# Attention of a four-part program: two of four batches projected inside the loop of units

### What is the reference?

```python
x = x + _L0_attn_a_ref(_layernorm(x, axis=-1), Wq, bq, Wk, bk, Wv, bv, Wo, bo)   # 16 heads of 8 channels, causal
x = x + _L0_ffn_ref(_layernorm(x, axis=-1), W1, W2, Wr)                          # 8 experts, 2 for each token
x = x + _L0_attn_b_ref(_layernorm(x, axis=-1), ...)
x = x + _L0_ffn_ref(_layernorm(x, axis=-1), W1, W2, Wr)
```

### What does the change do?

Batches 0 and 1 are projected ahead of the loop. Batches 2 and 3 are normalized and transposed there, into buffers that lie in the space of the expert weights, which are loaded from unit 6 on. Their projections, rotations and splits are spread over units 0 to 2 and the start of unit 3, by tables: `PREP_AT` for PE and DVE, `RESTS` for DVE, `PARTS_ACT` for ACT, `AHEAD_OF_MASKS` and `BEHIND_MASKS` for POOL. The five parts of `turns.angles` move to units 3 to 7. The output bias is added in units 0 to 2. SP issues the stores of the parts, batches 2 and 3 at the start of its units 2 and 4. ACT issues the seven loads of `turns.load`, which SP issued before. The query and key weights have a semaphore of their own, and x of batches 2 and 3 and the constants are loaded behind all projection weights. An ACT instruction early on takes the square root of a constant.

```diff
+        PREP_AT = {2: [(0, 0), (0, 1), (0, 3), (0, 4), (1, 0)], 3: [(1, 1), (1, 3), (2, 0), (2, 1), (2, 3)]}
+        PREP = {at: (b, r) for b, rounds in PREP_AT.items() for r, at in enumerate(rounds)}
+        RESTS = {(0, 4): (2, 0), (1, 3): (2, 1), (2, 2): (3, 0), (3, 0): (3, 1)}
+        PARTS_ACT = {(0, 3): ("first", 2, 0), (1, 0): ("second", 2, 0), (1, 2): ("first", 2, 1), (1, 4): ("second", 2, 1),
+                     (2, 1): ("first", 3, 0), (2, 3): ("second", 3, 0), (2, 4): ("first", 3, 1), (3, 1): ("second", 3, 1)}
+        AHEAD_OF_MASKS = {0: [("sums", 2, 0)], 2: [("third", 2, 1), ("sums", 3, 1)], 3: [("third", 3, 1)]}
+        BEHIND_MASKS = {0: [("sums", 2, 1), ("third", 2, 0), ("bias", 0, 0)], 1: [("sums", 3, 0), ("bias", 1, 0), ("bias", 2, 0)],
+                        2: [("third", 3, 0), ("bias", 3, 0)]}
+        ANGLES_FROM = 3
...
             transposed(0)
+            pe.wait_ge(s_wqk, 16)
+            pe.wait_ge(s_xc, 1)
+            for r in range(2):
+                project(0, r, ps[:, 2 + r, :])
+            transposed(1)
+            for r in range(2, 4):
+                project(0, r, ps[:, 2 + r, :])
             pe.wait_ge(s_wqkv, 16 * len(WQKV))
...
+            project(1, 4, ps[:, 7, :])
+            pe.wait_ge(s_rot, 8)
+            unread(5, 8)
+            transposed(2)
+            transposed(3)
...
+                    if j % 2 and (u, k) in PREP:
+                        bank_m_read(used)
+                        b, r = PREP[u, k]
+                        project(b, r, bankM)
+                        used = ("rotated", 4 * b + r) if r < 4 else ("values", b)
...
+                    if j % 2 and at in PREP:
+                        b, r = PREP[at]
+                        if r < 4:
+                            rotate(b, r, bankM)
+                        else:
+                            values(b, bankM)
+                    if j % 2 and at in RESTS:
+                        rests(*RESTS[at])
...
+            act.activation(warm[:, :], c["eps"][:, :], ACT.Sqrt)
...
             deviations(0)
             copy_xnT(0)
+            turns.load(act)
             deviations(1)
...
+                prepare(BEHIND_MASKS.get(u, ()))
+                if 0 <= u - ANGLES_FROM < turns.PARTS:
+                    turns.angles(pool, u - ANGLES_FROM, angle_temp, bias_temp)
...
+            store_parts(0)
+            sp.wait_ge(s_store[0], 64)
+            load_hats(0)
+            load_hats(1)
+            store_parts(1)
+            load_hats(2)
...
+                if u in (2, 4):
+                    store_parts(2 if u == 2 else 3)
                 if u + 1 < UNITS:
                     max_row(u + 1)
```

More of the change, by code:

```diff
@@ L757, in attention @@
         idle = Carver(router.rows[:, :, :, :].rearrange("p k t o -> p (k t o)"))
+        idle.take(2 * GT * ROW)
+        bias_temp = [idle.take(TOK)[0:3, :] for k in range(2)]
+        idle.take((NT + GT) * ROW - 2 * GT * ROW - 2 * TOK)
         angle_temp = idle.take(4 * (TPB + 1) * NF)
-        bias_temp = [idle.take(TOK)[0:3, :] for k in range(2)]
         early, late_q, late_k = Carver(vall[:, :, :].rearrange("p t d -> p (t d)")), \
@@ L890, in bank_m_read @@
                 what, n = use
-                pe.wait_ge(*{"rows": (s_mc, n + 1), "tail": (s_tc, n + 1), "transposes": (router.s_tc, n + 1),
+                pe.wait_ge(*{"rows": (s_mc, n + 1), "rotated": (s_rot, n + 1), "values": (s_v, n + 1),
+                             "tail": (s_tc, n + 1), "transposes": (router.s_tc, n + 1),
                              "logits": (router.s_lgc, n + 1), "ranks": (router.s_slot, n + 1)}[what])
@@ L1115, in _ @@
             dve.wait_ge(s_wqkv, 16 * len(WQKV))
-            rotate(0)
-            values(0)
+            for m in range(4):
+                rotate(0, m, ps[:, 2 + m, :])
+            values(0, ps[:, 6, :])
+            rests(0, 0)
+            rests(0, 1)
+            for m in range(4):
+                rotate(1, m, ps[:, 2 + m, :])
+            values(1, ps[:, 7, :])
             moments(2)
-            rests(0)
+            moments(3)
+            constants_bf()
+            rests(1, 0)
             normalize(2)
-            rotate(1)
-            values(1)
-            moments(3)
-            rests(1)
+            rests(1, 1)
             normalize(3)
-            rotate(2)
-            values(2)
-            constants_bf()
-            rests(2)
-            rotate(3)
-            values(3)
-            rests(3)
             router.start(dve)
@@ L1258, in o_copy @@
                 act.wait_ge(s_pv, u + 1)
+                if u < 4:
+                    act.wait_ge(s_rot, 4 * (B - 1) + u + 1)
                 if u >= 5:
@@ L1285, in _ @@
             turns.importance_exponentials(act)
-            for b in (2, 3):
+            for b in range(2):
                 act.wait_ge(s_store[b], 64)
@@ L1296, in _ @@
                         rows_copy(u + 1)
+                    if j % 2 and at in PARTS_ACT:
+                        which, b, k = PARTS_ACT[at]
+                        {"first": first_part, "second": second_part}[which](b, k)
                     if j % 2 and at in TAIL and TAIL[at][1] >= 4:
@@ L1344, in _ @@
             pool.memset(vext[:, :, :, DH:DH + 1], 1.0).then_inc(s_fill, 1)
-            for b in range(B):
-                sums(b)
-                third_parts(b)
-            pool.wait_ge(s_wo, 32)
-            pool.wait_ge(s_xn, NT)
-            for b in range(B):
-                xb = x[:, b * TPB:(b + 1) * TPB, :]
-                pool.tensor_tensor(xb, xb, bc(w["bo"][:, :], TPB, 1), ALU.add).then_inc(s_bo, 1)
+            for b in range(2):
+                for step in (sums, third_part):
+                    for k in range(2):
+                        step(b, k)
             pool.wait_ge(s_const, 16 * (len(consts) - 1))
@@ L1361, in _ @@
             for u in range(UNITS):
+                prepare(AHEAD_OF_MASKS.get(u, ()))
                 if u in (6, 10, 14):
```

233 lines of the change are left out of this document (110 added, 123 removed).

### What did one profiled run look like?

The page is one execution under the profiler, slowest core; times in us unless marked ns, Lnnn a source line. Parts: engine busy times, 40 slices in busy tenths (PEclk is TensorE's granted clock), DMA queues, the critical chain, the costliest instruction groups (busy, mean ns, idle before and its releaser), DMA issues. The chain is left out here.

```text
span 602.9 us, 12218 instructions
## 1 busy us (share of the span) xinstructions
PE 503.5 (84%) x3527; PEld 351.6 (58%) x3528; DVE 384.3 (64%) x1284; ACT 239.4 (40%) x488; POOL 317.8 (53%) x372
## 2 busy tenths in 40 slices
PE   2998999989989976876998497899987948778990
PEld 1444554545545435866998243644565637778990
DVE  3787978887897775751546657641496675634454
ACT  1232677757676842331444332201012314334440
POOL 1447258944266575474454667045152667764542
PEclk9998999999999987997999599799997997999996
DMA  7067113224322114443446100000000113222254
GB/s 198 26 187 236 42 56 101 81 77 125 102 71 64 46 37 114 113 112 89 109 116 174 45 0 0 1 1 1 0 1 0 32 39 81 85 81 71 72 157 118
DMA packets 46536, 46.11 MB, mean 76 GB/s; under 512 B 8677, under 2 KB 39968, under 8 KB 46336
## 3 DMA queue, kind: packets, MB, share of 16 engines
q1 hardware_dynamic: 36128, 30.57, 18.7%
q0 software_dynamic: 4544, 9.35, 4.6%
q10 hardware_dynamic: 5808, 5.51, 2.9%
HBM read 31.68 MB, written 15.12 MB: 78 GB/s over the span
## 5 line engine op out<-in xcount | busy, mean ns | idle before, releaser
L1294 ACT ACTIVATE store<-ps 128x512 f32<-128x512 f32 x160 | 90.6, 595 | 43.7 <-PE ps L855 43.3
L1071 DVE TENSOR_REDUCE at_mx<-ps 128x1 f32<-128x512 f32 (+1 forms) x128 | 73.0, 615 | 14.6 <-PE ps L842 14.2
L473 POOL DMA_INDIRECT expert_rows<-r_rows,r_sloti x64 | 62.7, 979 | 33.9 <-DVE r_sloti L311 17.2
L840 PE MATMUL ps<-at_hats 72*128 72x512 bf16 (+3 forms) x256 | 68.5, 305 | 5.3 <-DVE at_mx L1071 3.5
L1376 POOL TENSOR_SCALAR_AFFINE_SELECT store<-store 128x512 f32<-128x512 f32 x64 | 38.8, 634 | 44.5 <-ACT store L1294 44.4
L659 POOL DMA_INDIRECT expert_results<-at_vall x39 | 38.4, 983 | 45.0 <-DVE at_vall L601 36.5
L855 PE MATMUL ps<-at_hats 74*128 74x512 bf16 (+3 forms) x256 | 60.3, 299 | 1.1 <-DMA at_hats<-at_mT 1.1
L659 POOL DMA_INDIRECT expert_results<-store x39 | 38.1, 978 | 33.2 <-DVE store L601 26.7
L842 PE MATMUL ps<-c_mask_q_bf,c_ident_bf 128*128 128x128 bf16 x256 | 50.1, 221 | 0.0
L872 PE MATMUL ps<-store,at_vext 128*32 128x128 f32 (+3 forms) x512 | 48.7, 458 | 1.3 <-ACT at_oT_more L1261 1.3
L633 PE MATMUL ps<-at_vall,at_hats 128*128 128x128 f32 x312 | 44.8, 291 | 3.5 <-issue 2.0
(11 more groups left out here) (313 smaller groups left out, 1041.7 us busy)
## 6 DMA issues: line engine op xcount, KB each, us to landing
at_hats<-parts SPq DMA_DIRECT2D x48, 96.0 KB
at_hats<-parts SPq DMA_DIRECT2D x16, 288.0 KB
moe_w<-moe_w_dram SPq DMA_DIRECT2D x8, 512.0 KB, 4.4
store<-ssm_tables_dram SPq DMA_DIRECT2D x35, 86.0 KB
at_vall<-expert_rows SPq DMA_DIRECT2D x39, 64.5 KB, 1.9
store<-expert_rows SPq DMA_DIRECT2D x39, 64.5 KB
sm_gates<-expert_results SPq DMA_DIRECT2D x8, 256.0 KB, 3.2
parts<-store ACTq DMA_DIRECT2D x12, 128.0 KB
```

What stands on the lines that cost most here:

```text
L473: pool.indirect_dma_start(self.xs_dram[:, :], bass.IndirectOffsetOnAxis(self.sloti[:, n, k:k + 1], 0), self.rows[:, k, n, :], None).then_i ...
L840: pe.matmul(bankA(n)[:, col:col + (t + 1) * P], hatq[0:MROW, slot, h, t * P:(t + 1) * P], hatk[0:MROW, slot, h, 0:(t + 1) * P], start=True ...
L1071: m = dve.tensor_reduce(mx[:, u % 2, t, h:h + 1], bankA(n)[:, 0:(t + 1) * P], AX.X, ALU.max)
L1294: act.activation(pt[:, u % 2, j // 2, S * (j % 2):S * (j % 2 + 1)], bankB(n), ACT.Exp).then_inc(s_e, 1)
```

### What were the times without the change?

| | us |
|---|---|
| median of 3 runs (604.91 to 608.40) | 605.39 |
| the profiled execution | 604.65 |
| its span, first to last instruction | 602.9 |
| PE busy (share of the span) | 503.5 (84%) |
| DVE busy | 384.3 (64%) |
| POOL busy | 317.8 (53%) |
| ACT busy | 239.4 (40%) |
| mean granted TensorE clock, share of full | 0.941 |

### What happened to the run time?

The edit saved 1.1% of the run time.

The changed kernel takes 602.29 us (median of 16 runs, 593.58 to 610.39) where the kernel before takes 605.46 (16 runs, 600.64 to 609.74). The ratio is 0.989, with a 95% interval of 0.9855 to 0.9925. The two traced executions, 605.27 and 604.65 us, differ by 0.6 us the other way.

What follows compares the result with a forecast made beforehand. DVE was taken to bound the prologue and unit 0, PE units 1 and 2. Terms -15.7 + 4.0 + 5.7 + 2.0 + 1.2 = -2.8 on 604.65 gave 601.9, by the median 602.6; range 597 to 608.

Steps and rivals of the forecast that it cites:

- faster rival: Start gain is kept; late costs of POOL and the hold don't come, old stall goes: -7.2, 598.2 us; chance 0.26.
- start of the loop: Prologue: first maximum at 36.5, unit 0 at 50.9 instead of 66.6, 15.7 us earlier; 13.0 to 18.4.
- unit 0: Four rotations and one split lengthen DVE, its bound, by 4.0 us; PE's projections of 3.6 us fit beside.
- units 1, 2, PE's work: Two projections and one values product each on PE, their bound: 2.85 us per unit, +5.7 in all.
- hold of `negate`: POOL running unbroken behind masks of units 0 to 2 holds DVE's `negate`: one loss of +1.2 us, bounds 0 and 3.6.
- old stall in unit 6: PE's loss of 1.19 us at 122.05, behind masks made late by angle part 4, goes away.
- unit 8, PE waits for POOL: Router's rows behind angle part 3 come 2.5 us into unit 8; PE loses some 2.2 us, first mask included.
- unit 9: After angle part 4 (10.1 us) in unit 8, POOL's masks are late again, by about 1 us for PE.
- Bound by DVE's order of work, not by transfers: Prologue before: unit 0's data ready near 38, unused until the forties while DVE and PE work through batches 1 to 3.
- One sign of being wrong: Units 0 to 2 longer than 12 us, with PE waiting for rotations, would show the forecast wrong.
- Transfers: Rival: in the prologue, unit 0's parts arrive 5 us after PE needs them; start gains 10.6, time 607.7 us; chance 0.10.
- slower rival: DVE and POOL hold each other at every end of units 0 to 8, 10.7 us: 612.1 us; chance 0.06.

Runs made afterwards that it cites:

- e10: e6 with POOL waiting behind the masks of units 0 and 1 until more exponentials are done, so its sums, third part and bias follow `negate`; ratio 0.9814.
- e6: Changed kernel with angle parts 0 and 1 in unit 3, 2 in unit 4, 3 in unit 5, part 4 split over units 7 and 8; 594.16 us, ratio 0.9817.
- e3: Changed kernel with all four batches projected, rotated and split ahead of the loop, its new order, buffers, stores, loads and early root kept; ratio 1.0035.
- e4: Changed kernel with all four batches projected ahead of the loop and the angles back in units 0 to 4; ratio 0.9867.
- e7: Changed kernel with the four additions of the output bias moved from units 0 to 2 to units 3 and 4; one run of 612.28 us.
- e12: Kernel before with only PE altered: from batch 1 on, projections ahead of the next batch's transposes, two runs of unread matmuls left out; ratio 1.0027.
- e5: Changed kernel with the move of the angles undone, so that they are in units 0 to 4 again; ratio 0.9878.
- e1: The changed kernel run once more without any alteration; 599.29 us, ratio 0.9887.
- e8: Changed kernel with the seven loads of the spectral layer issued by SP again, behind the constants; one run of 602.37 us.
- e2: Changed kernel with part 3 of the angles behind the masks of unit 7 and part 4 split over units 8 and 9; 599.79 us, ratio 0.992.
- e9: e6 with one more unread matmul on PE ahead of the first transposes; ratio 0.9825.
- e11: e6, e8 and e10 joined: angles early, seven loads on SP, POOL's work of units 0 and 1 behind `negate`; 593.67 us, ratio 0.9788.

### Why was the prediction right, and where it was not?

The forecast, 602.6, lies 0.3 us from the median of 602.29. By the ratio of 0.989 the change is worth 6.7 us and not 2.8, and 598.8 would have been right, near the faster rival's 598.2. Either way the number is in part luck: a sum of errors that nearly cancel.

| term | predicted | trace of the changed kernel |
|---|---|---|
| start of the loop | -15.7 (13.0 to 18.4) | -20.6 |
| unit 0 | +4.0 | +3.8 |
| units 1, 2, PE's work | +5.7 | +6.5 (by e10) |
| hold of `negate` | +1.2 | +1.9 (by e10) |
| old stall in unit 6 | -1.2 | -1.3 |
| unit 8, PE waits for POOL | +2.2 | +2.2 |
| unit 8, half clock | not foreseen | +4.4 |
| unit 9 | +1 | 0 |

The measured terms come to -3.1. Unit 11 of that trace is 1.6 us longer, at a mean clock of 0.85; e6's trace does not have that. Units 3 and 7 are 0.4 us longer, and the work behind the loop 1.7, so that the traced execution ends 0.6 us after that of before. From the start of unit 15 to the end the fourteen traces take 388.5 to 395.4 us, so the 1.7 is inside their spread. The forecast's own range, 599.5 to 606.5, is narrower than its bounds: taken all one way they give 595.5 to 611.2.

- **The start** is the step that failed, outside its own bounds. Two terms were mis-sized. The first maximum was put at 36.5 and came at 33.6: DVE's work took about 17 us and not 18.7, and it waited about 1.2 us and not 2.7. Four rotations took 3.0 and 2.7 us and not the 3.33 of the earlier trace rows, a row in which they followed PE's projections of 0.90 each; a normalization took 2.1 and not 2.5. And the 13.5 us from the first maximum to unit 0 were not a pace: in that stretch of before the clock was at half from 54.1 to 57.5, right behind PE's wait of 2.04 us. In the changed kernel PE has no such wait there, the clock stays full, and the stretch takes 12.5; the 0.9 us added for chunks that lie no longer ready did not come. In e3, e4 and e7, where the clock falls there, it takes 13.6, 14.5 and 13.8.
- **"Bound by DVE's order of work, not by transfers"** was wrong for the end of the prologue before: e12 shows a store that a split waits for. The forecast survived since it added up the new path and did not subtract from the old.
- **Unit 0** came out at +3.8 for +4.0, but not as argued. PE's projections were to fit beside DVE's work; yet PE is busy for 9.77 of 10.58 us, 3.6 more than before, and DVE for 9.10, and DVE waits 1.35 us for PE in all (1.01 for a projection, 0.34 for a chunk), PE 0.40 for DVE. So PE's added work set the length more than DVE's, and the match is luck. **Units 1 and 2** were PE's, with projections of 1.1 us in place of the prologue's 0.90. One sign of being wrong that the prediction named came there: both lasted over 12 us, and PE waited for DVE's values (0.53) and a rotation (0.36).
- **POOL's lateness** came to the tenth: part 3 through 7.1 us into unit 7 (127.5), the router's rows at 11.8 (11.7 predicted), PE's wait 2.15. Of this last the parts differ: the 2.2 had PE wait some 1.5 us for the rows and then for the first mask; in the trace PE wants the rows already 0.45 us into the unit, and it waits for no mask. What was missed is that the clock falls at such a pause in the middle of dense work; that made the price three times as high in this trace and more in e1.
- **The hold** came from the sum and the third part, one POOL instruction for each half of `negate`. The Trainium skill ("SBUF — State Buffer", Who interferes with whom) has the one that starts first keep the ports for its whole instruction; the trace agrees here, where L1106 ends at 58.44 with the sum (58.40) and L1108 at 59.54 with the third part (59.52).
- **Rivals.** Transfers came level with DVE (PE waited 0.41 us for parts, 0.53 in e7, nothing in the others), since DVE was 3 us earlier than forecast; they cost the start 0.5 us at most. At the unit ends beyond 0 and 1 `negate` took at most 1.0 us in all, and in the changed kernel only the held split in unit 3 made PE wait longer than before (0.51 us), so the slower rival did not come. The faster rival has the number that the ratio gives, but not by its mechanism: both late costs came in the traces, POOL's (2.15 us of PE) and the hold (1.9), and the start was 4.9 us better than forecast.

### What carries over to other kernels?

When work moves from a prologue into a loop whose bound is the same engine, price what it costs there first: here (e5 against e4) 14.9 us of earlier start came back as 12.1 in three units, and the reorder, the buffers and the stores that came with the change were worth more by unit 3 than the move. Before late work is put on a side engine, look who waits for the next thing in its queue: a pause of 2 us on PE was followed by 7 to 24 us at half clock in unit 8. A stretch that is carried over as a duration must be looked up for its granted clock.

### What did the runs show of the hardware?

- In all five traces with PE's pause of 2.13 to 2.15 us early in unit 8 (changed, e1, e3, e7, e8) the granted clock fell to half (1.2 GHz) within the pause or up to 1.3 us behind it, for 6.8 to 23.9 us. In the other nine traces, before among them, it did not fall there. So too ahead of the loop: with all four batches there PE waits for the first maximum (2.04 us in before, 2.12 in e3, 2.13 in e4, 5.30 in e12), and in all four traces the clock fell within that wait or up to 0.8 us behind it, for 3.4 to 6.8 us. At the pauses of 1.19 to 1.23 us in unit 6 (before, e4, e12) it did not fall. At PE's shorter pauses in units 10 and 11 (0.8 and 0.6 us in most) it fell in eight of the fourteen traces, and not in others with the same pauses; what decides is open.
- The moment at which the clock first became full varied from 12.5 to 19.4 us between executions of the same prologue, and unit 0 mostly started with it: at 44.9 for 12.5 to 13.0 (e2, e5, e8), at 45.5 to 46.1 for 15.2 and 15.3 (e1, changed), at 47.0 to 47.4 for 18.1 to 19.4 (e6, e9, e10, e11; in e8, e9 and e11 the prologue is slightly altered). e7 is the exception: full at 12.7, at half again from 33.1 to 36.6, and unit 0 at 47.1. More work for PE at 5 us did not hasten it. The Trainium skill ("TensorE: Matmul & The Clock Gate", Part 1) has the warm-up differ from run to run of one kernel; the traces agree.
